# A DLRM tower on one core: pairwise products by single samples in four array quarters, and a changed start and tail

## What was changed

The products are made sample by sample, 27 by 27, each into one of four quarters of the output partitions (start partitions 0, 32, 64 and 96). `gs` then has one layout for all partitions, and a tile is written to `fold` by one transfer instead of four. The ids of the first two units come as one row of 1536 numbers, spread to all partitions by matmuls with a vector of ones; before, this was so for the first unit only, and the second unit's ids were a broadcast transfer of 512 KB. Five matmuls on zeros are added at the start on TensorE. The top layers run in four batches of 128, and transposes of gathered groups are put at other places.

```diff
-TOP = [(0, 1), (1, 3), (3, 4)]
+TOP = [(t, t + 1) for t in range(NT)]
-BEFORE_UNIT = [[], [], [(0, 0), (0, 1)], [(0, 2), (0, 3)], [(1, 0), (1, 1)], [(1, 2), (1, 3)], [(2, 0), (2, 1)]]
-AFTER_UNITS = [(2, 2)]
-AFTER_BANK = {(0, 0): (2, 3)}
+BEFORE_UNIT = [[], [], [(0, 0), (0, 1)], [(0, 2), (0, 3)], [(1, 0)], [(1, 1), (1, 2)], [(1, 3), (2, 0)]]
+AFTER_UNITS = [(2, 1)]
+AFTER_LAYER = {(1, 0): (3, 2), (1, 1): (3, 3)}
+BEFORE_TOP = {1: (3, 1)}
+AFTER_BANK = {(0, 0): (2, 2), (0, 2): (2, 3), (1, 2): (3, 0)}
...
-        e_t = sb("e_t", [D, BATCH // PAIR, F, PAIR])
+        e_t = sb("e_t", [D, BATCH, F])
...
-                if k >= 1:
+                if k >= 2:
                     to, from_ = ids_of(k)
                     sp.dma_start(to, from_).then_inc(ids_in[k % IDS_RING], 16)
...
-                for s in range(S):
-                    first = HALF * (s // PAIR) + s % PAIR
-                    sp.dma_start(fold[t, s, :].rearrange("(f n) -> f n", f=F),
-                                 gs[first:first + PAIR * F - 1:PAIR, t, s % PAIR, :, :].rearrange("p g b -> p (g b)")
-                                 ).then_inc(fold_out[t], 16)
-                sp.wait_ge(fold_out[t], 16 * S)
+                sp.dma_start(fold[t], gs[:, t, :, :].rearrange("p g b -> p (g b)")).then_inc(fold_out[t], 16)
+                sp.wait_ge(fold_out[t], 16)
...
                     for g in range(PER_BANK):
-                        for h in range(S // PAIR):
-                            pair = (t * GS + PER_BANK * j + g) * (S // PAIR) + h
-                            both = e_t[:, pair, :, :].rearrange("p f s -> p (f s)")
-                            to = bank[HALF * h:HALF * h + PAIR * F, i % GRAM_BANKS, g * PAIR * F:(g + 1) * PAIR * F]
+                        for s in range(S):
+                            both = e_t[:, t * P + GS * s + PER_BANK * j + g, :]
+                            to = bank[QUARTER * s:QUARTER * s + F, i % GRAM_BANKS, g * F:(g + 1) * F]
                             last = nc.tensor.matmul(to, both, both, start=True, stop=True)
...
+            def warm_up(n):
+                for _ in range(n):
+                    nc.tensor.matmul(bank[:, 4, :], zeros[:, 0:P], zeros, start=True, stop=True)
+
+            pe.wait_ge(zeros_ready, 1)
+            warm_up(3)
+            for i, b in enumerate((7, 5, 6)):
+                if i == 1:
+                    warm_up(1)
+                pe.wait_ge(row_ids_ready, 2 + int(i > 0))
+                nc.tensor.matmul(bank[:, b, :], ones[:], row_ids[:, i * BATCH:(i + 1) * BATCH], start=True, stop=True
+                                 ).then_inc(ids_spread, 1)
+            warm_up(1)
...
             for t in range(NT - 1):
                 products(t)
-            transpose_group(3, 0)
-            transpose_group(3, 1)
             top_layers(0)
-            transpose_group(3, 2)
-            transpose_group(3, 3)
+            transpose_group(*BEFORE_TOP[1])
+            top_layers(1)
             products(NT - 1)
-            top_layers(1)
             top_layers(2)
+            top_layers(3)
```

More of the change, by code:

```diff
@@ L39 @@
 GS = P // S
-PAIR = 2
-HALF = 64
+QUARTER = P // S
 PER_BANK = 8
@@ L82, in sem @@
             return ctx.enter_context(nc.semaphore(name))
-        fold = nc.dram_tensor("fold", (NT, S, F * F * GS), fp32, kind="Internal").ap()
+        fold = nc.dram_tensor("fold", (NT, P, F * GS), fp32, kind="Internal").ap()
         idx = sb("idx", [P, NT, NUM_SPARSE], i32)
@@ L91, in dlrm_tower @@
         ids_all = space[:, TABLES:].bitcast(i32).rearrange("p (r n) -> p r n", r=IDS_RING)
-        gs = space[:, 0:NT * PAIR * F * GS].rearrange("p (t s g b) -> p t s g b", t=NT, s=PAIR, g=F)
+        gs = space[:, 0:NT * F * GS].rearrange("p (t g b) -> p t g b", t=NT, g=F)
         table_hi = sb("table_hi", [P, 2, 2, CMAX * D], f32r)
@@ L95, in dlrm_tower @@
         one_hot = sb("one_hot", [P, OH_RING, 2 * BATCH], f32r)
-        ids0_i = sb("ids0_i", [1, BATCH], i32)
-        ids0 = sb("ids0", [1, BATCH], f32r)
+        first_ids = 3 * BATCH
+        unused = table_lo[:, 1, :, :].rearrange("p i n -> p (i n)")
+        row_ids = unused[0:1, 0:first_ids]
+        zeros = unused[:, first_ids:first_ids + BATCH]
         ones = sb("ones", [1, P], f32r)
@@ L111, in dlrm_tower @@
         b2 = sb("b2", [P, N2])
-        h1 = sb("h1", [P, N1, 2 * P])
-        h2 = sb("h2", [P, N2, 2 * P])
-        y = ids0_i[:, :].bitcast(fp32)
+        hidden = sb("hidden", [P, max(N1 * P + N2 * P, first_ids)])
+        row_ids_i = hidden[0:1, 0:first_ids].bitcast(i32)
+        h1 = hidden[:, 0:N1 * P].rearrange("p (n b) -> p n b", n=N1)
+        h2 = hidden[:, N1 * P:(N1 + N2) * P].rearrange("p (n b) -> p n b", n=N2)
+        y = dense[0:1, :]
         ps = ctx.enter_context(nc.psum_tensor("ps", [P, 8 * 512], fp32))
@@ L126, in dlrm_tower @@
         ids_in = [sem(f"ids_in{i}") for i in range(IDS_RING)]
[L127 to L130, removed]
+        row_ids_in = sem("row_ids_in")
+        row_ids_ready = sem("row_ids_ready")
+        ids_spread = sem("ids_spread")
+        ids_kept = sem("ids_kept")
         numbers_cut = sem("numbers_cut")
@@ L138, in dlrm_tower @@
         iota_ready = sem("iota_ready")
+        zeros_ready = sem("zeros_ready")
         row_no_ready = sem("row_no_ready")
@@ L182, in group_places, with gs_part @@
             f = G0 + 4 * q
-            pairs = slice(t * P // PAIR, (t + 1) * P // PAIR)
-            return e_t[:, pairs, f:f + len(GROUPS[q]), :].rearrange("p g f s -> p f g s")
+            return e_t[:, t * P:(t + 1) * P, f:f + len(GROUPS[q])].rearrange("p b f -> p f b")
         def gram_bank(i):
-            return bank[0:HALF + PAIR * F, i % GRAM_BANKS, 0:PER_BANK * PAIR * F]
+            return bank[:, i % GRAM_BANKS, 0:PER_BANK * F].rearrange("p (b g) -> p g b", g=F)
+        def gs_part(i):
+            t, j = divmod(i, NBANK)
+            return gs[:, t, :, PER_BANK * j:PER_BANK * (j + 1)]
         def top_bank(b, i):
@@ L204, in _ @@
         def _(sp):
-            sp.dma_start(ids0_i[:], oh_ids[:, 0:BATCH]).then_inc(ids0_in, 16)
+            sp.dma_start(row_ids_i, oh_ids[:, 0:first_ids]).then_inc(row_ids_in, 16)
             for k, unit in enumerate(UNITS):
@@ L237, in _ @@
                 sp.wait_ge(gs_dve, NBANK // 2 * (t + 1))
-                for s in range(S):
-                    first = HALF * (s // PAIR) + s % PAIR
-                    sp.dma_start(fold[t, s, :].rearrange("(f n) -> f n", f=F),
-                                 gs[first:first + PAIR * F - 1:PAIR, t, s % PAIR, :, :].rearrange("p g b -> p (g b)")
-                                 ).then_inc(fold_out[t], 16)
-                sp.wait_ge(fold_out[t], 16 * S)
-                by_seven = fold[t, :, 0:FOLD_Q * 7 * GS].rearrange("s (q n) -> q s n", n=7 * GS)
+                sp.dma_start(fold[t], gs[:, t, :, :].rearrange("p g b -> p (g b)")).then_inc(fold_out[t], 16)
+                sp.wait_ge(fold_out[t], 16)
+                flat = fold[t].rearrange("(s f) n -> s (f n)", s=S)
+                by_seven = flat[:, 0:FOLD_Q * 7 * GS].rearrange("s (q n) -> q s n", n=7 * GS)
                 sp.dma_start(z[0:FOLD_Q, t, :, :, :].rearrange("p s c b -> p s (c b)"),
                              by_seven[:, :, GS:(1 + SLOTS) * GS]).then_inc(z_in[t], 16)
+                by_diagonal = flat[:, 0:26 * 28 * GS].rearrange("s (i n) -> i s n", n=28 * GS)
                 for c, (i0, at) in enumerate([(0, 7), (0, 14), (FOLD_R, 7)]):
-                    by_diagonal = fold[t, :, 0:26 * 28 * GS].rearrange("s (i n) -> i s n", n=28 * GS)
                     sp.dma_start(z[FOLD_Q:ZP, t, :, c, :], by_diagonal[i0:i0 + FOLD_R, :, at * GS:(at + 1) * GS]
@@ L280, in _ @@
         def _(dve):
+            nc.vector.memset(zeros.bitcast(fp32), 0.0).then_inc(zeros_ready, 1)
             dve.wait_ge(iota_ready, 4)
@@ L283, in _ @@
             nc.vector.tensor_copy(row_no[:, 1, :], row_no_i[:, 1, :]).then_inc(row_no_ready, 1)
-            nc.vector.memset(ones[:].bitcast(fp32), 1.0).then_inc(ids0_ready, 1)
-            dve.wait_ge(ids0_in, 16)
-            nc.vector.tensor_copy(ids0[:], ids0_i[:]).then_inc(ids0_ready, 1)
+            nc.vector.memset(ones[:].bitcast(fp32), 1.0).then_inc(row_ids_ready, 1)
+            dve.wait_ge(row_ids_in, 16)
+            nc.vector.tensor_copy(row_ids[:, 0:BATCH], row_ids_i[:, 0:BATCH]).then_inc(row_ids_ready, 1)
+            nc.vector.tensor_copy(row_ids[:, BATCH:], row_ids_i[:, BATCH:]).then_inc(row_ids_ready, 1)
             dve.wait_ge(numbers_cut, 2)
@@ L302, in _ @@
                     next_halves = [(i, h) for h in range(2) for i in range(len(UNITS[k + 1]))]
-                if k == 0:
-                    dve.wait_ge(ids0_kept, 1)
+                if k <= 1:
+                    dve.wait_ge(ids_kept, 1 + 2 * k)
                 else:
-                    dve.wait_ge(ids_in[k % IDS_RING], 16 * (k // IDS_RING + int(k % IDS_RING > 0)))
```

(73 more changed lines are left out.)

## The computation

```python
e = stack([tbl_f[ids[:, f]] for f in range(26)], axis=1)          # 512 x 26 x 128
combined = concatenate([dense[:, None, :], e], axis=1)            # 512 x 27 x 128
inter = einsum('bfd,bgd->bfg', combined, combined)[:, iu, ju]     # pairs f < g: 351
h = concatenate([dense, inter, dense], axis=1)                    # 607
h = maximum(h @ W_top1 + b_top1, 0)                               # 512
h = maximum(h @ W_top2 + b_top2, 0)                               # 256
y = h @ W_top3                                                    # 1
```

## The kernel as it stood

| | before |
|---|---|
| profiled execution | 111.26 us |
| its span | 109.4 us |
| TensorE busy (weight loads beside it) | 96.3 us, 88% (80.9 us, 74%) |
| VectorE, ScalarE, GpSimd busy | 62.4, 39.8, 58.1 us |
| TensorE on the chain that ended last | 73% |
| one-hot matmuls (two lines, 204 records) | 42.9 + 41.9 us |
| product matmuls (512 records) | 13.9 us |
| top-layer matmuls, L493, L495 and L508 | 5.8 + 12.5 + 7.5 us |
| gathers on GpSimd (56) | 56.8 us, 1014 ns each, the last at about 76 us |

### Its profile

The page is one execution under the profiler, slowest core; times in us unless marked ns, Lnnn a source line. Parts: engine busy times, 40 slices in busy tenths (PEclk is TensorE's granted clock), DMA queues, the critical chain, the costliest instruction groups (busy, mean ns, idle before and its releaser), DMA issues.

```text
span 109.4 us, 2305 instructions
## 1 busy us (share of the span) xinstructions
PE 96.3 (88%) x929; PEld 80.9 (74%) x929; DVE 62.4 (57%) x106; ACT 39.8 (36%) x76; POOL 58.1 (53%) x68
## 2 busy tenths in 40 slices
PE   0499199999999999999999999995995959999992
PEld 0177077788888888888888789984983948884991
DVE  2583799999999999999977503422110220111111
ACT  4446048059068079074016243134124201101211
POOL 4777777777777777777777777777000000000000
PEclk9999959999999999999999999999999999999999
DMA  2899998889769976115992112545423223210000
GB/s 51 257 344 293 382 327 262 314 230 373 254 142 326 343 221 225 48 51 169 337 281 58 48 48 54 144 121 152 126 66 101 61 60 105 53 39 0 0 0 0
DMA packets 10485, 17.70 MB, mean 162 GB/s; under 512 B 4673, under 2 KB 6340, under 8 KB 10474
## 3 DMA queue, kind: packets, MB, share of 16 engines
q1 hardware_dynamic: 8532, 13.82, 38.3%
q0 software_dynamic: 1792, 3.67, 12.5%
q10 hardware_dynamic: 150, 0.06, 0.2%
HBM read 16.05 MB, written 1.50 MB: 160 GB/s over the span
## 4 chain that ended last, share of the span: by engine, by line
PE 73%; DMA 11%; SPq 5%; ACT 3%; issue 3%; DVE 2%; ACTq 0%
PE ps L535 21%; PE ps L539 20%; PE ps L495 10%; PE ps L469 7%; DMA space<-in_oh_ids 7%; PE ps L508 6%; PE ps L447 4%; PE ps L493 4%; DMA fold<-space 3%; DMA z<-fold 2%; SPq L241 1%; PE ps L515 1%; DVE table_lo L294 1%; SPq L217 1%; SPq L214 1%
## 5 line engine op out<-in xcount | busy, mean ns | idle before, releaser
L274 POOL DMA_INDIRECT rows<-in_tbl,idx x56 | 56.8, 1014 | 17.6 <-issue 16.8
L535 PE MATMUL ps<-one_hot,table_hi 128*128 128x512 f32 x102 | 42.9, 420 | 3.8 <-DVE one_hot L321 3.8
L539 PE MATMUL ps<-one_hot,table_lo 128*128 128x512 f32 x102 | 41.9, 410 | 0.2 <-DVE table_lo L294 0.2
L321 DVE TENSOR_SCALAR one_hot<-space,row_no 128x1024 fp32r<-128x1024 int32 (+1 forms) x60 | 39.2, 689 | 3.9 <-PE ps L539 2.3
L535 PEld LDWEIGHTS ps<-one_hot,table_hi 128*128 128x128 f32 x102 | 20.5, 201 | 9.2 <-DVE one_hot L321 3.1
L539 PEld LDWEIGHTS ps<-one_hot,table_lo 128*128 128x128 f32 x102 | 20.6, 202 | 4.9 <-DVE table_lo L294 0.7
L363 ACT CAST table_hi<-space 128x512 fp32r<-128x512 f32 (+1 forms) x24 | 14.2, 646 | 23.0 <-PE ps L539 15.1
L294 DVE TENSOR_TENSOR table_lo<-space,table_hi 128x512 fp32r<-128x512 f32 (+1 forms) x24 | 17.0, 712 | 2.0 <-DMA space<-in_oh_ids 2.0
L469 PE MATMUL ps<-e_t 128*54 128x54 f32 x512 | 13.9, 214 | 1.5 <-ACT e_t L376 1.0
L469 PEld LDWEIGHTS ps<-e_t 128*54 128x54 f32 x512 | 13.2, 130 | 2.4 <-ACT e_t L376 1.2
L330 DVE COPY space<-ps 118x432 f32<-118x432 f32 x8 | 4.9, 609 | 14.6 <-PE ps L469 14.6
(11 more groups left out here) (28 smaller groups left out, 20.2 us busy)
## 6 DMA issues: line engine op xcount, KB each, us to landing
space<-in_tbl SPq DMA_DIRECT2D x8, 448.0 KB, 4.6
space<-in_oh_ids SPq DMA_DIRECT2D x5, 512.0 KB, 6.6
space<-in_tbl SPq DMA_DIRECT2D x3, 576.0 KB, 4.0
fold<-space SPq DMA_DIRECT2D x16, 91.1 KB
rows<-in_tbl,idx POOLq DMA_INDIRECT x56, 4.5
space<-in_tbl SPq DMA_DIRECT2D x12, 64.0 KB, 4.3
w<-in_w SPq DMA_DIRECT2D x1, 702.0 KB
z<-fold SPq DMA_DIRECT2D x4, 156.0 KB
```

The source lines that it names most:

```text
L274: nc.gpsimd.indirect_dma_start(out=rows[:, t, n, :], out_offset=None, in_=tables[f], in_offset=bass.IndirectOffsetOnAxis(ap=idx[:, t, f:f ...
L321: nc.vector.tensor_scalar(one_hot[:, n % OH_RING, 0:n_ids], ids_all[:, k % IDS_RING, 0:n_ids], row_no[:, by, c:c + 1], None, ALU.is_equal) ...
L535: nc.tensor.matmul(bank[:, 2 * (k % 2) + i, :], table_hi[:, k % 2, i, rows_c], picked, start=c == 0, stop=False)
L539: last = nc.tensor.matmul(bank[:, 2 * (k % 2) + i, :], table_lo[:, k % 2, i, rows_c], picked, start=False, stop=c == CHUNKS[k] - 1)
```

## On the chip

The edit cost 8.3% of the run time.

The changed kernel takes 120.33 us (median of four runs, 120.16 to 120.71) beside 111.45 us for the kernel before (110.55 to 113.12): a ratio of 1.083, 95% interval 1.075 to 1.091. It is slower, and outside the predicted range of 97 to 109 us.

What follows compares the result with a forecast made beforehand. The prediction took TensorE (88% busy) to bound nearly all of the span and summed -3.5 - 1.5 (start) - 2 (fold write) - 2 (products) + 1 (batches) = -8 us, giving 103 us, range 97 to 109 us.

Steps and rivals of the forecast that it cites:

- Products: Sample-by-sample products on TensorE: 256 records of 27 columns a tile overlap more in four quarters, gaining 0.5 us a tile, 2 us.
- The way to the slower side: Products: 26 ns is an issue floor per record whatever its columns; 512 more records add 13.5 us against 6 saved, 117 us; slower 0.17.
- Columns as the price of a record: Products on TensorE: a float32 record costs 0.87 ns a column, so 54 columns should take 47 ns without overlap.
- Start: One-hot units: second unit follows at about 10 us instead of 13.8, saving 3.5 us; no idle stretch, about 1.5 us more.
- One fold write: Middle, before the first top batch: one write a tile leaves one issue instead of four, about 2 us off the wait.
- Four batches of 128: Top layers: slightly more cost per column and one more round of dependent activations, plus 1 us.
- The clock: Counted only at the start: without the idle stretch some eight records run at 0.23 us, about 1.5 us gained.

## Looking back

### Why the prediction was wrong

The main cause of the measured 120.3 us is the supply of instructions to TensorE. The prediction took a product record to cost what the array needs for it; cutting each product of two samples into single samples doubles the records, and each is a weight load and a matmul. In the changed kernel the records run 9.5 to 15 ns apart where nothing holds them up, and the 256 instructions of 128 records are used up in 1.7 to 2.1 us (3.0 where transposes stand among them), but the next 256 come only 3.5 to 4.1 us after the ones before; from the end of the first stop on, 15.6 us pass (66.72 to 82.33) in which 554 product records run, 28 ns each with a group of transposes among them, against 26 ns before for records of two samples. The profile shows it as 9.7 us of idle time between products that no semaphore ends (7.5 us ahead of the first top batch, 2.2 us in the last tile), and as one packet of the instruction queue for each burst. Two runs settle it: with half the product records left out and long matmuls of at least the same TensorE time in their place, the changed kernel took 108.7 us; with 12 further long matmuls of about 1 us each among the unchanged products it took 121.3 us in one execution, 0.9 us more. Array time was nearly free; instructions were not. That what TensorE waits for is the block itself is read from the queue's packets and these two runs; no record of the wait exists.

The Trainium skill, "Runtime: NRT & Kernel Launch", section "Instruction fetch mechanics", says that an engine's instruction memory is refilled in blocks of 16 KiB, 256 instructions, while the current block runs, and that crossing a block is mostly hidden. The trace agrees on the block (12 packets for 0.20 MB; bursts of 127 or 128 records) and not on the hiding (1.1 to 2.2 us bare at each block).

Point by point:

- **Products, predicted to gain 0.5 us a tile, 2 us in all (11 ns a record; 13 ns would have been no change).** This is the step that failed. The array did its part, 13.6 ns in the first bank and 9.5 ns at the start of the last tile, but the sum had no term for bringing in 512 more weight loads and matmuls; leaving out half the product records gave 11.6 us back. Before, 128 records lasted 3.37 us, just about as long as a block takes to come, so the products of before had hardly a gap to warn of it (0.15 us in one place).
- **The way to the slower side, a floor of 26 ns a record, 117 us.** Right in direction and nearly in size, by another mechanism: that floor is there with two halves and not with four quarters (13.6 and 9.5 ns). Its own terms, 13.5 us more and 6 saved, add up to 118.8 us on the 111.3 of before, not 117. The Trainium skill, "TensorE: Matmul & The Clock Gate", section "Wait — 56ns, not 53.3ns?", states that starts are never less than about 25 ns apart; the 13.6 and 9.5 ns of this trace, in four quarters, differ, and the measurement decides.
- **Columns as the price of a record (0.87 ns a column).** Wrong for small products in two halves: with the moving columns of the old products halved, and the weights left at 54 columns, a record still took 26 to 28 ns, and the kernel before became slower by 11%. Whether the weights' 27 columns or the four quarters make the records of the changed kernel quicker was not separated.
- **Start, predicted to gain 5 us.** The units ended 2.2 us earlier, of which 0.4 us is a group of four transposes moved behind them. The first unit began 1.6 us later on TensorE (6.2 us against 4.6), behind the matmuls on zeros and ids; the second began at 12.2 us, not 10, and VectorE paced it until 20 us. The new start alone took 111.1 to 111.8 us beside 110.2 and 111.7: its units ended only 0.6 us earlier, after a 0.8 us wait for gathered rows, and the first folded products came no sooner.
- **One fold write, predicted to gain 2 us.** Right in size: 3.2 us from its issue to the read's (68.01 to 71.21), before 5.1. It lies off the path, since TensorE was still at products when the data came.
- **Four batches of 128, predicted to cost 1 us.** Wrong either way: with the old products the new tail costs 5.7 us, in waits for folded data of 3.3 and 2.9 us that let the clock fall to 1.2 GHz; with the new products it saves 4.3 us, part of which may be the moved transposes.
- **The clock had no term for the middle.** After the first gaps it was at 1.2 GHz from about 68 us on, and the first top batch needed 7.0 instead of 6.0 us to its last layer.

Without the starvation the change would have been worth some 2%, an estimate from the run with half the product records: 108.7 beside 110.9 us.

### What to carry to other kernels

Before cutting matmuls into smaller ones, count instructions, not only columns: compare the time that 128 short records take with the time that a block of 256 instructions takes to come (3.5 us here), and expect gaps in long stretches where the records take less. A long matmul set among the short ones then costs little (twelve of about 1 us each cost 0.9 us here), so it may pay to interleave short products with useful long work; no run here tried that. A tail is tuned to the stage ahead of it: the same tail, with its places for the transposes, cost 5.7 us behind one form of the products and saved 4.3 us behind the other. An earlier start moves waits, too: the transposes that had never waited for gathered rows then did, by 0.8 us.

### What the runs showed of the hardware

- TensorE stopped after 214 product records in the first stretch and after 217 in the last tile's products. Both come behind a stretch of long matmuls; that the stock brought in meanwhile lasts that long is an inference.
- In four quarters records of 27 by 27 ran 9.5 to 15 ns apart as long as instructions were there; in two halves, with 54 columns of weights, records ran 26 to 28 ns apart, whether 54 or 27 columns moved.
- A stretch used 256 instructions in 3.3 to 3.7 us nearly without a gap (old products, products with long matmuls among them); where TensorE could use them in 1.7 to 2.1 us, blocks came every 3.5 to 4.1 us.
- Writing `e_t` with a stride of 27 elements instead of pairs of two doubled ScalarE's copies (1256 against 655 ns for 512 columns, and 655 again with the pairs put back); it was off the path but for 0.9 us ahead of the products, against 0.3 us before.
